# GpSimd's table building in a four-layer kernel, moved from the routing of layer 0 to the expert stages of layers 0 and 1

## The edit

GpSimd finishes the constants that layer 0's choice needs, signals, and then waits for the first silu (`silu_ready`). Masks, splits 0 and 1, decay and the first lag group come behind that wait, the splits ahead of the decay. Lag groups 1 to 3 wait for `xlo_ready` 2, which is what the dense experts also wait for; split 2 stays behind the lags. VectorE waits for the masks' own signal in the softmax. The helper functions move up unchanged.

```diff
             pool.wait_ge(loaded["consts"], 16)
-            pool.wait_ge(loaded["types"], 16)
...
-            nc.gpsimd.tensor_scalar(subj_b[:, :], ids_f[0:SUBJ, 2 * B:3 * B], pidx[0:SUBJ, :], None, ALU.is_equal)
+            nc.gpsimd.tensor_scalar(subj_b[:, :], ids_f[0:SUBJ, 2 * B:3 * B], pidx[0:SUBJ, :], None, ALU.is_equal).then_inc(consts_ready, 1)
...
+            pool.wait_ge(silu_ready, 1)
+            pool.wait_ge(loaded["types"], 16)
             chain(nc.gpsimd.tensor_copy(types_f[:, :], types_i[:, :]))
...
             nc.gpsimd.memset(mask_tmp[:, :, :], 0.0).then_inc(consts_ready, 1)
 
+            split1(0)
+            split1(1)
             chain(nc.gpsimd.memset(decay[:, :], 1.0))
             chain(nc.gpsimd.memset(decay[:, :].rearrange("p (b s) -> p b s", s=S)[:, :, 0:1], 0.0))
             pool.wait_ge(alpha_ready, 1)
             nc.gpsimd.tensor_scalar(decay[:, :], decay[:, :], alpha[:, 1:2], None, ALU.mult).then_inc(decay_ready, 1)
...
-            split1(0)
-            split1(1)
-            for g in range(STEPS2 // LAG_GROUP):
+            lags(0)
+            pool.wait_ge(xlo_ready, 2)
+            for g in range(1, STEPS2 // LAG_GROUP):
                 lags(g)
             split1(2)
...
             dve.wait_ge(spread_ready, 1)
+            dve.wait_ge(consts_ready, 2)
             chain(tt(soft[:, :, :], psum[:, 7, 0:TILES * S].rearrange("p (t s) -> p t s", s=S), mask_add[:, :, :],
                      ALU.add))
```

More of the change, by code:

```diff
@@ L622, in lags @@
                 pool.wait_ge(lagw_ready, g + 1)
+            pool.wait_ge(silu_ready, 1)
+            pool.wait_ge(loaded["types"], 16)
+            chain(nc.gpsimd.tensor_copy(types_f[:, :], types_i[:, :]))
+            chain(nc.gpsimd.tensor_scalar(type_sel[:, 0, :], types_f[:, :], 0.0, None, ALU.is_equal))
+            chain(nc.gpsimd.tensor_scalar(type_sel[:, 1, :], types_f[:, :], 1.0, None, ALU.is_equal))
+            chain(nc.gpsimd.tensor_tensor(type_sel[:, 2, :], type_sel[:, 0, :], type_sel[:, 1, :], ALU.add))
+            chain(nc.gpsimd.tensor_scalar(type_sel[:, 2, :], type_sel[:, 2, :], -1.0, 1.0, ALU.mult, ALU.add))
+            for k, name in enumerate(("mask_pre", "mask_post", "mask_cloze")):
+                sel = bc(type_sel[:, k, :], 2, S)
+                mask = bc(field("consts", name), 1, TILES)
+                count = field("consts", "counts")[:, k:k + 1]
+                if k == 0:
+                    nc.gpsimd.tensor_tensor(mask_add[:, :, :], mask, sel, ALU.mult)
+                    chain(nc.gpsimd.tensor_scalar(seen[:, :], type_sel[:, k, :], count, None, ALU.mult))
+                    continue
+                nc.gpsimd.tensor_tensor(mask_tmp[:, :, :], mask, sel, ALU.mult)
+                chain(nc.gpsimd.tensor_scalar(seen_tmp[:, :], type_sel[:, k, :], count, None, ALU.mult))
+                nc.gpsimd.tensor_tensor(mask_add[:, :, :], mask_add[:, :, :], mask_tmp[:, :, :], ALU.add)
+                chain(nc.gpsimd.tensor_tensor(seen[:, :], seen[:, :], seen_tmp[:, :], ALU.add))
+            nc.gpsimd.memset(mask_tmp[:, :, :], 0.0).then_inc(consts_ready, 1)
             split1(0)
             split1(1)
-            for g in range(STEPS2 // LAG_GROUP):
+            chain(nc.gpsimd.memset(decay[:, :], 1.0))
+            chain(nc.gpsimd.memset(decay[:, :].rearrange("p (b s) -> p b s", s=S)[:, :, 0:1], 0.0))
+            pool.wait_ge(alpha_ready, 1)
+            nc.gpsimd.tensor_scalar(decay[:, :], decay[:, :], alpha[:, 1:2], None, ALU.mult).then_inc(decay_ready, 1)
+            lags(0)
+            pool.wait_ge(xlo_ready, 2)
+            for g in range(1, STEPS2 // LAG_GROUP):
                 lags(g)
```

## The computation

```python
# layer 0: 16 experts, each token goes to the best 2, capacity 4 per batch
h = silu(einsum('enc,ech->enh', slots, w_gate)) * einsum('enc,ech->enh', slots, w_fc)
x = x + collect(einsum('enh,ehc->enc', h, w_proj))
# layer 1: softmax pooling under a mask by prompt type, then 8 experts, each with its best 256 tokens
p = softmax(where(mask, scores, -1e30));  pooled = einsum('bjl,bld->bjd', p, x) / count
hid = gelu(einsum('ekh,ehf->ekf', pooled[I], W1) + b1)          # I: top 256 tokens of each expert
# layer 2: exponential moving averages h = alpha * h + b_t, 32 of them blended, then a low-rank FFN
# layer 3: a linear map per subject, then 8 experts with gates of the best 2
```

## The kernel as it stood

| | before |
|---|---|
| median of 3 runs | 314.69 us |
| profiled execution, its own time / its span | 312.13 us / 310.3 us |
| busy: TensorE / VectorE / ScalarE / GpSimd | 88% / 57% / 37% / 37% |
| chain that ended last: TensorE / VectorE / GpSimd | 60% / 22% / 5% |
| GpSimd: types and masks, from / to | 20.34 / 28.6 us |
| GpSimd: decay row | 28.57 / 32.7 us |
| GpSimd: splits of experts 0 and 1 | 32.64 / 36.6 us |
| GpSimd: lag tables, four groups | 36.60 / 66.3 us |
| GpSimd: splits of experts 2 / 3, start | 91.66 / 97.75 us |
| first silu of layer 0's experts | 53.20 us |
| softmax of layer 1 on VectorE | 73.17 to 79.3 us |
| threshold rounds, from / to | 85.19 / 103.4 us |

### One profiled run, no edit

How to read it: one execution, slowest core, us unless ns; L and a number is a source line. 1 busy time by engine, 2 the same in 40 slices (tenths; PEclk the granted TensorE clock), 3 DMA queues, 4 the chain that set the end, 5 groups by cost and what they waited for, 6 DMA issues and landing times.

```text
span 310.3 us, 5150 instructions
## 1 busy us (share of the span) xinstructions
PE 272.0 (88%) x1961; PEld 217.2 (70%) x1961; DVE 178.0 (57%) x445; ACT 114.0 (37%) x195; POOL 114.0 (37%) x136
## 2 busy tenths in 40 slices
PE   8986986889889996589989895988998999999994
PEld 6566875877567994579973453563776988899994
DVE  3584996433688556563416955353476554555554
ACT  3533013324497011335338501367565313222230
POOL 4779999950013003398112248600003220222000
PEclk9995798999999999799999999799979997999999
DMA  6869900160000206111012222000000000000002
GB/s 180 285 234 433 417 41 2 15 256 2 1 2 1 74 6 217 28 28 36 2 34 60 61 60 56 8 2 0 0 2 1 0 2 0 2 1 0 2 0 68
DMA packets 12280, 20.32 MB, mean 65 GB/s; under 512 B 1688, under 2 KB 9368, under 8 KB 11360
## 3 DMA queue, kind: packets, MB, share of 16 engines
q1 hardware_dynamic: 11360, 17.56, 16.1%
q0 software_dynamic: 896, 2.44, 2.8%
HBM read 18.90 MB, written 1.10 MB: 64 GB/s over the span
## 4 chain that ended last, share of the span: by engine, by line
PE 60%; DVE 22%; POOL 5%; ACT 5%; DMA 5%; issue 3%; DVEq 0%; POOLq 0%; ACTq 0%
PE psum L1197 9%; PE psum L684 6%; PE psum L686 5%; PE psum L685 5%; PE psum L977 3%; PE psum L964 3%; PE psum L848 2%; DVE slot_out L1631 2%; PE psum L1035 2%; PE psum L762 2%; DMA big<-in_l_small,lang_tok 2%; POOL big L542 1%; PE psum L786 1%; PE psum L951 1%; PE psum L771 1%
## 5 line engine op out<-in xcount | busy, mean ns | idle before, releaser
L1428 ACT ACTIVATE big<-psum,sb_l_small 128x512 f32<-128x512 f32 x32 | 21.9, 689 | 47.0 <-PE psum L686 47.0
L684 PE MATMUL psum<-x_hi,w_hi 128*128 128x512 f32 x80 | 34.2, 427 | 1.6 <-ACT big L1428 1.0
L1865 DVE SCALAR_TENSOR_TENSOR big<-psum,sb_l_small,big 128x512 f32<-128x512 f32 x32 | 23.9, 750 | 19.5 <-ACT big L1428 14.1
L686 PE MATMUL psum<-x_hi,w_lo 128*128 128x512 f32 x80 | 32.4, 405 | 0.0
L685 PE MATMUL psum<-x_lo,w_hi 128*128 128x512 f32 x80 | 32.3, 404 | 0.0
L1197 PEld LDWEIGHTS psum<-sb_l_down,big 128*128 128x128 f32 x256 | 29.6, 192 | 0.5
L1197 PE MATMUL psum<-sb_l_down,big 128*128 128x128 f32 x256 | 29.7, 275 | 0.0
L589 POOL CAST w_hi<-sb_l_gatefc 128x256 fp32r<-128x256 f32 x8 | 3.2, 397 | 70.1 <-PE psum L686 70.1
L691 PEld LDWEIGHTS psum<-ones_h 128*128 128x128 bf16 x369 | 25.4, 110 | 2.6 <-issue 1.4
L691 PE MATMUL psum<-ones_h 128*128 128x128 bf16 x369 | 26.0, 240 | 1.1 <-DVE ones_h L1462 1.1
L1883 DVE SCALAR_TENSOR_TENSOR x_tok<-psum,gate,x_tok 128x128 f32<-128x128 f32 x64 | 18.0, 344 | 13.6 <-PE psum L1197 13.6
(11 more groups left out here) (368 smaller groups left out, 559.3 us busy)
## 6 DMA issues: line engine op xcount, KB each, us to landing
sb_l_w<-in_l_w SPq DMA_DIRECT2D x2, 2048.0 KB, 14.1
sb_l_w<-in_subj_w SPq DMA_DIRECT2D x32, 64.0 KB, 1.8
sb_l_gatefc<-in_l_gatefc SPq DMA_DIRECT2D x1, 1024.0 KB, 4.7
sb_l_proj<-in_l_proj SPq DMA_DIRECT2D x1, 1024.0 KB, 7.7
sb_l_down<-in_l_down SPq DMA_DIRECT2D x1, 1024.0 KB, 20.3
sb_l_gatefc<-in_l_gate SPq DMA_DIRECT2D x1, 1024.0 KB, 5.0
sb_l_proj<-in_l_up SPq DMA_DIRECT2D x1, 1024.0 KB, 7.2
pos_rows_a<-slot_of_token SPq DMA_DIRECT2D x4, 256.0 KB, 4.4
```

What stands on the lines that cost most here:

```text
L684: mm(dst, w_hi[:, buf, w], x_hi[:, cols], start=True, stop=False)
L686: return mm(dst, w_lo[:, buf, w], x_hi[:, cols], start=False, stop=True)
L1428: nc.scalar.activation(silu3[:, u % 2, :], psum[:, u % 2, :], ACT.Silu, bias=field("l3_small", "gate_b")[:, e * FCH3 + k:e * FCH3 + k + 1] ...
L1865: stt(hid[:, 0, (e % 2) * 2 + k, halves[h]], psum[:, 2 + u % 2, :], field("l3_small", "up_b")[:, e * FCH3 + k:e * FCH3 + k + 1], silu3[:, ...
```

## Forecast, written ahead of the run

The prediction took VectorE, partly stretched by GpSimd's work, to bound layer 0's routing. Its terms, 7.8 - 1.2 - 3.1 - 0.8 = 2.7 us gained, gave 312.0 us, range 308.8 to 315.2.

## Timing with the edit

The edit saved 1.3% of the run time.

The changed kernel takes 311.15 us (median of 8 runs, 308.02 to 312.84) beside 314.76 us for the kernel before; the ratio is 0.987 with a 95% interval of 0.982 to 0.992. Some executions of a kernel run at a lower granted clock than its others and take longer; the ratio leaves the slowest of them out. The profiled execution took 308.55 us, its span is 306.8 us against 310.3.

What follows compares the result with a forecast made beforehand.

Steps and rivals of the forecast that it cites:

- VectorE's instructions with two SBUF operands, and its plain tensor-scalars, wait for GpSimd's running instruction: In layer 0's routing: such VectorE instructions seem to wait for GpSimd, reductions and PSUM readers don't; comparison 0.92 against some 0.29 us.
- the 128x128 comparison that the prediction read: Layer 0's routing: the two-operand comparison at 33.88 us takes 0.92 against some 0.29 us, ending with GpSimd's split at 34.66.
- The dispatch gives 5 us: Layer 0's dispatch: 1.5 us gained in four placements, 1 in the compare, 1 in probabilities, 1.5 or more in eight combines.
- The norm gives 1.3 and the choice 2 us: Layer 0's norm and expert choice: VectorE freed of GpSimd gains about 1.3 us and 2 us on the path.
- The sum had allowed 0.7 us for fillers: Layer 0's routing: TensorE's fillers ahead of the dispatch may hide part of the 8.5 us gain, so 7.8 is taken.
- The softmax loses 1.2 us to the first lag group: Softmax: the first lag group ends some 23 us behind the silu, beside it, making about 1.2 us of new stalls.
- The rounds lose 3.1 us net: Eight threshold rounds: lag instructions hold the threshold add about 0.55 us each, 4.4 in all, less 1.3 already paid.
- The delayed weight splits 2 and 3 cost layer 1's choice behind the rounds 0.8 us: Choice behind the threshold rounds: splits 2 and 3 come later and cost it 0.8 us.
- The way to the slower side: Threshold rounds: the flag stalls too, each round loses over 1.2 us, fillers hide more gain; 316.5 us; chance of slower 0.13.
- the net of 2.7 us: Whole kernel: routing gain 7.8 less softmax 1.2, rounds 3.1 and the choice behind them 0.8 gives 2.7 us.

## Afterwards

### Why the prediction was right, and where it was right by luck

The main cause of the 3.6 us (314.76 to 311.15, ratio 0.987): the lag tables no longer run on GpSimd beside VectorE's dispatch arithmetic in layer 0. That stretch fell from 13.72 to 8.94 us and the gate products behind it from 5.44 to 3.81, while the eight threshold rounds, where the tables went, rose from 18.46 to 22.37. With the lag tables moved alone the ratio was 0.988, with 8.96 us in that stretch and 3.81 in the gate products; with a load of 20 additions put back on GpSimd the changed kernel took 320.0 us (ratio 1.022). Step by step:

- *VectorE's instructions with two SBUF operands, and its plain tensor-scalars, wait for GpSimd's running instruction.* Right for most, and shown by the load: the four scalings of the norm went from 1.11 to 4.20 us. A held threshold add ended with GpSimd's instruction (78.90 and 78.89 us); the 128x128 comparison that the prediction read ended 0.14 us behind it (34.80 and 34.66). The Trainium skill, "SBUF — State Buffer", section "Who interferes with whom", states that a VectorE instruction with two SBUF inputs contends with a GpSimd instruction that reads SBUF, and that the lock is exclusive. The held add agrees, but inside GpSimd's tensor-scalars, which read SBUF as well, the same add took its usual 0.16 us; there the measurement decides.
- *The dispatch gives 5 us* (1.5 placements, 1 compare, 1 probabilities, 1.5 combines). Measured 4.78: 1.49, 0.32, 1.35 and 1.46 in those rows, 0.15 in one more.
- *The norm gives 1.3 and the choice 2 us.* VectorE did become 1.07 us faster in the norm's rows and about 2.1 in the choice, but the choice passed on only 0.80: its 70 fillers took 5.93 us, partly at half clock, and ended it. The sum had allowed 0.7 us for fillers (8.5 less 7.8; the terms as listed add up to 8.3), and ahead of the dispatch, not here. This is one reason why moving softmax masks, decay row and weight splits out as well adds so little; in the traces the norm, choice and softmax together gain 1.9 us over the lag tables alone, and the measured times do not resolve even that.
- *Nothing was forecast for TensorE.* The wait of 2.95 us for the combines went, and with it the half clock of the gate products: 1.62 us, in the changed kernel and with the lag tables alone too. That the wait made the clock fall is argued from this: the one profile with the wait has 5.44 us for these products, the five without it 3.81 each. Another 0.76 us came in the router's products, which ran less at half clock. Both terms were missing.
- *The softmax loses 1.2 us to the first lag group.* It lost 0.43: one short product was held (0.59 for 0.17 us); a two-operand difference beside a tensor-scalar of GpSimd was not (0.42 us as before).
- *The rounds lose 3.1 us net, all by stalls of the threshold add (two operands, one element per partition).* They lost 3.91, of which stalls are 1.73 (2.98 less 1.25). The estimate let every lag instruction hold the add; the tensor-scalars, about half of a group's time, did not. The rest was 1.6 us of TensorE at half clock and 0.6 of a wait for the count (0.86 us), which was 0.27 in the kernel before, where the add of the same round took 1.07 us. With lag groups 1 to 3 left out the ratio was 0.974 and the rounds 20.0 us, 18.5 less that execution's own dip of the clock.
- *The delayed weight splits 2 and 3 cost layer 1's choice behind the rounds 0.8 us.* They cost it nothing: they ended at 100.31 us, and it began at 100.40.
- *The way to the slower side: the rounds' flag, a tensor-scalar on one element per partition, stalls too.* It did not: it took 0.16 us in every round.

So the net of 2.7 us came near the measured 3.6 in part by luck. Gains without a term (1.62 and 0.76 us of TensorE) and losses that stayed out (0.8 in the softmax, 0.8 behind the rounds) more than covered the choice (1.2 short) and the rounds (0.8 more lost); by these stages the gain is 4.7 us, and the start, 1.25 us later in the changed kernel's profile, took a part of it back.

Open: what makes TensorE's clock fall for some 3 us at the start of the rounds. The profile of the kernel before has no such fall there; all profiles with tables moved have it. Ahead of it TensorE was idle for 1.99 us in the changed kernel and for 1.09 in the kernel before; but with lag groups 1 to 3 left out it was idle for 1.09 us too, and the clock fell all the same. Open as well: why GpSimd's tensor-scalars do not hold the add.

### What to carry to other kernels

Work on GpSimd that is off the critical path can still be paid for on VectorE: look in the timeline for one VectorE instruction with two durations (0.29 and 0.92 us for the same comparison) and for what GpSimd ran at the longer one. Move such work to a stretch where VectorE reads PSUM (its 128x512 sums with PSUM in layer 0 took 0.69 us beside GpSimd's work and without it) or idles, and price the place where it lands as well as the one it leaves: here the rounds took back 3.9 of 9.0 us. Before counting a freed VectorE chain as time, look at what TensorE does beside it: fillers sized for the old chain became its limit here, and where TensorE's wait went, its clock stayed up.

### What the runs showed of the hardware

- A two-operand add of one element per partition on VectorE waited up to 1.02 us (1.18 against 0.16) for the end of a two-operand instruction of GpSimd, but took its usual 0.16 us inside GpSimd tensor-scalars of about 1.57 us (three times in the changed kernel; a fourth took 0.30).
- The other way, a GpSimd tensor-scalar was stretched: the mask of the first lag group took 2.85 us beside VectorE's tensor-scalars of the dispatch (2.38 us for the four that began 0.02 us behind it) and 1.57 in the changed kernel (there the four took 2.06).
- The changed kernel's runs go with TensorE's mean granted clock: 308.02 us at 0.961, 311.28 at 0.945, 312.45 at 0.918. Single runs spread over 4.8 us, more than most stages gained, and each profile is one such run: a stage read from it carries that run's clock.
